# Three score banks in turn, one bank for the chunk work, and the V product moved by one slot

**Profiler page.** The page is one execution under the profiler, slowest core; times in us unless marked ns, Lnnn a source line. Parts: engine busy times, 40 slices in busy tenths (PEclk is TensorE's granted clock), DMA queues, the critical chain, the costliest instruction groups (busy, mean ns, idle before and its releaser), DMA issues.

```text
span 1705.8 us, 55706 instructions; the slowest of 8 cores (1686.0 to 1705.8 us)
## 1 busy us (share of the span) xinstructions
PE 1481.8 (87%) x23466; PEld 596.3 (35%) x23466; DVE 1266.0 (74%) x2567; ACT 1152.2 (68%) x2037; POOL 335.3 (20%) x380
## 2 busy tenths in 40 slices
PE   3799999998898998999989889989999988978399
PEld 1523333333333333333333333323333333222166
DVE  4688878887587787788887686877888875964243
ACT  2247777886686786788887677777788865957110
POOL 3301201221312221220130331032022232210000
PEclk9779999999899999999999999999999999989689
DMA  4220112122313122121132131131111242114220
GB/s 113 79 68 27 45 49 92 48 85 67 97 52 89 49 67 91 35 63 53 35 106 82 54 108 55 50 92 51 51 32 54 57 111 85 53 46 92 56 57 5
DMA packets 89212, 110.95 MB, mean 65 GB/s; under 512 B 35810, under 2 KB 61018, under 8 KB 88833
## 3 DMA queue, kind: packets, MB, share of 16 engines
q1 hardware_dynamic: 87233, 106.99, 21.9%
q10 hardware_dynamic: 1728, 0.39, 0.1%
HBM read 80.77 MB, written 25.97 MB: 63 GB/s over the span
## 4 chain that ended last, share of the span: by engine, by line
PE 48%; ACT 14%; issue 9%; DVE 9%; DMA 9%; SPq 6%; POOL 4%; ACTq 0%; POOLq 0%; DVEq 0%
PE score L1025 12%; ACT Pt L1275 12%; PE wsum L1036 12%; PE aux L959 5%; DVE mxs L1574 5%; PE aux L982 5%; DMA tq<-t_pad 5%; PE aux L1003 4%; PE score L1191 3%; POOL OPc L1835 3%; PE two L1015 2%; SPq L660 1%; SPq L666 1%; ACT late_img L1313 1%; PE aux L969 1%
## 5 line engine op out<-in xcount | busy, mean ns | idle before, releaser
L1574 DVE TENSOR_REDUCE mxs<-two 128x1 f32<-128x512 f32 x1536 | 1005.1, 683 | 285.3 <-PE two L1015 280.2
L1275 ACT ACTIVATE Pt<-score,escale 128x512 f32<-128x512 f32 x1536 | 972.7, 685 | 341.9 <-PE score L1025 334.6
L1025 PE MATMUL score<-Q,K 56*32 56x512 f16 x6144 | 554.4, 391 | 78.7 <-ACT Pt L1275 52.8
L1015 PE MATMUL two<-K,Q 54*32 54x512 f16 x6144 | 561.4, 395 | 17.7 <-DVE mxs L1574 17.5
L1036 PE MATMUL wsum<-Pt,Vh 128*32 128x256 f32 x6144 | 501.0, 398 | 41.6 <-POOL Vh L1817 38.7
L1025 PEld LDWEIGHTS score<-Q,K 56*32 56x32 f16 x6144 | 130.5, 89 | 474.9 <-ACT Pt L1275 371.2
L1036 PEld LDWEIGHTS wsum<-Pt,Vh 128*32 128x32 f32 x6144 | 122.3, 108 | 286.3 <-issue 240.6
L1015 PEld LDWEIGHTS two<-K,Q 54*32 54x32 f16 x6144 | 129.5, 89 | 52.4 <-DVE mxs L1574 51.1
L1817 POOL COPY Vh<-Vall 128x144 f32<-128x144 f32 x96 | 29.8, 316 | 590.9 <-PE wsum L1036 562.9
L959 PE MATMUL aux<-x_split,w_split 128*128 128x512 f32 (+1 forms) x322 | 120.1, 474 | 0.0
L1835 POOL TENSOR_TENSOR OPc<-OPc,Rb 120x396 f32<-120x396 f32 (+2 forms) x66 | 67.5, 1064 | 166.0 <-DMA tq<-t_pad 166.0
(11 more groups left out here) (194 smaller groups left out, 966.8 us busy)
## 6 DMA issues: line engine op xcount, KB each, us to landing
qkp<-parts SPq DMA_DIRECT2D x48, 256.0 KB, 2.2
o_pad<-On SPq DMA_DIRECT2D x384, 20.6 KB
blocks<-t_pad SPq DMA_DIRECT2D x112, 65.8 KB, 2.3
blocks<-t_pad SPq DMA_DIRECT2D x56, 131.5 KB, 2.8
Q<-qkp SPq DMA_DIRECT2D x96, 72.0 KB
K<-qkp SPq DMA_DIRECT2D x96, 72.0 KB
Rb<-rden_pad SPq DMA_DIRECT2D x36, 185.6 KB
blocks<-t_pad SPq DMA_DIRECT2D x28, 197.2 KB, 2.9
```

Of the source, the lines that this page charges most:

```text
L1015: last = mm(ring_bank(at)[32 * j:32 * j + 32, :], Q6[rows, b, i * P + 32 * j:i * P + 32 * j + 32], K6[rows, b, half * BANK:(half + 1) * BA ...
L1025: last = mm(score[half][32 * j:32 * j + 32, :], K6[rows, b, i * P + 32 * j:i * P + 32 * j + 32], Q6[rows, b, half * BANK:(half + 1) * BANK ...
L1275: act.activation(Pt[:, i % 4, half * BANK:(half + 1) * BANK], score[half][:, :], ACT.Exp, scale=escale[:, n // (SPLIT * HEADS):n // (SPLIT ...
L1574: dve.tensor_reduce(mxs[:, n % 2, half, i:i + 1], ring_bank(ring(n, e)), AX_X, ALU.max).then_inc(max_done, 1)
```

**Timings so far.**

- median of 3 executions: 1705.57 us (1705.17 to 1710.01)
- profiled execution: 1707.58 us
- its span, slowest core (of 1686.0 to 1705.8): 1705.8 us
- TensorE matmuls busy: 1481.8 us (87%)
- VectorE busy: 1266.0 us (74%)
- ScalarE busy: 1152.2 us (68%)
- GpSimd busy: 335.3 us (20%)
- 1536 row maxima on VectorE: 1005.1 us, 683 ns each
- 1536 exponentials on ScalarE: 972.7 us, 685 ns each
- mean granted TensorE clock, core 4: 0.949

**Computes.**

```python
for wr, br, wqkv, we, be in ((wr1, br1, wqkv1, we1, be1), (wr2, br2, wqkv2, we2, be2), (wr3, br3, wqkv3, we3, be3)):
    cols = unfold(t)                       # 288 x 4096
    cols_n = layernorm_cols(cols, ln_g, ln_b)
    cols = emha(cols_n, wr, br, wqkv, we, be) + cols
    t = fold(cols)
# emha: 8 heads of 18, the 4096 tokens in 4 spans of 1024
xr = jnp.einsum('bdn,ed->ben', x, wr) + br[None, :, None]
q, k, v = jnp.split(xr.transpose(0, 2, 1) @ wqkv.T, 3, axis=-1)
attn = jax.nn.softmax(jnp.einsum('bhsnd,bhsmd->bhsnm', q, k) * SCALE, axis=-1)
o = jnp.einsum('bhsnm,bhsmd->bhsnd', attn, v)
```

**Patch.** The scores of `p2` go round three banks, the chunk, fold and convolution work uses one bank in place of two. The V product comes two slots behind, between the two halves of a slot. The chunk's steps are laid out anew (they wait for the one bank to be emptied), and the slots of chunks, folds, weights, normalisation and the copy of V for the next head are moved to fit.

```diff
-CHUNK_SLOT = (178, 202, 234, 266, 298, 330, 362, 394)
+CHUNK_SLOT = (180, 207, 234, 266, 298, 330, 362, 394)
+BEGIN.update({3: 6, 4: 42, 5: 69, 6: 109})
-VALUE_SLOTS = (6, 7)
+VALUE_SLOTS = (5, 7)
+SPREAD_AT = 12
+QK_AT = (14, 15, 16, 18, 19, 20)
+REST_AT = 22
+V_AT = (28, 29, 25, 26)
+TAKE_AT = (30, 27)
+SCALE_AT = (17, 21, 24)
+SPLIT_AT = (18, 22, 25)
+RESIDUE_AT = (19, 23, 26)
+STORE_AT = (21, 24, 28)
-FOLD_SLOT = (165, 177, 229, 293)
-LOAD_SLOT = (142, 170, 206, 270)
+FOLD_SLOT = (169, 186, 240, 304)
+LAST_THIRD = 229
+LOAD_SLOT = (142, 173, 206, 270)
+NORM_SLOT = (147, 175, 211, 275)
-WEIGHT_SLOTS = (38, 40, 42, 44, 70, 72, 74, 76)
+WEIGHT_SLOTS = (37, 39, 41, 43, 100, 102, 104, 106)
...
-        score = [bank("score0"), bank("score1")]
+        score = [bank("score0"), bank("score1"), bank("score2")]
...
-        aux = [bank("aux0"), bank("aux1")]
+        aux = bank("aux")
...
         def pair(g):
-            return score if g < LEAD and g % 2 else aux
+            if g >= LEAD:
+                return aux, aux
+            return (score[0], score[1]) if g % 2 else (aux, score[2])
+        def score_bank(at):
+            return score[at % 3]
...
             def p2(n, i, half):
-                need(pe, exp_done, 2 * (KT * n + i) + half - 1)
+                at = 2 * (KT * n + i) + half
+                need(pe, exp_done, at - 2)
...
-                    last = mm(score[half][32 * j:32 * j + 32, :], K6[rows, b, i * P + 32 * j:i * P + 32 * j + 32],
+                    last = mm(score_bank(at)[32 * j:32 * j + 32, :], K6[rows, b, i * P + 32 * j:i * P + 32 * j + 32],
...
                     p2(n, i, half)
                     if ahead:
                         p1(n + AHEAD, i, half)
-                if slot:
-                    pv(*divmod(slot - 1, KT))
+                    if half == 0 and slot > 1:
+                        pv(*divmod(slot - 2, KT))
...
             def qkv(g, t, i):
...
-                        need(pe, vt_used, 2 * (g - (1 if g < LEAD else 0)))
-                        need(pe, new_ready, folded)
-                    if t == 1 and spread_in_aux:
-                        pe.wait_ge(rstd_done, g + 1)
+                        if g < LEAD:
+                            need(pe, vt_used, 2 * (g - 1))
+                        else:
+                            pe.wait_ge(rstd_done, g + 1)
+                    elif g >= LEAD:
+                        pe.wait_ge(qn_ready, 3 * g + 1)
...
-                if i == 1 and n:
+                if i == 2 and n:
                     take_o(n - 1)
...
-                if i == 4 and n + 1 < STEPS:
+                if i == 2 and n + 1 < STEPS:
                     values(n + 1)
...
-                    if slot == fold_load(p) + 2:
+                    if slot == LAYER_SLOTS * (p // SPLIT) + NORM_SLOT[p % SPLIT]:
                         normalise(p)
                         covered(p)
```

More of the change, by code:

```diff
@@ L136 @@
 OWN_NORM = STEPS - 2
-WEIGHT_SLOTS = (38, 40, 42, 44, 70, 72, 74, 76)
+WEIGHT_SLOTS = (37, 39, 41, 43, 100, 102, 104, 106)
 GAIN_SLOT = 8
[L142 to L145, removed]
+SCALE_SLOTS = (45, 111)
+BIAS_SLOTS = (108, 109, 110)
+BIAS_STORES = (112, 113, 114)
+LATE_SLOTS = range(116, 126)
 UNITS_SLOT = SLOTS - 150
@@ L156, in begun @@
 def begun(fold):
+    if fold == LAYERS * SPLIT - 2:
+        return LAYER_SLOTS * (LAYERS - 1) + LAST_THIRD
     return LAYER_SLOTS * (fold // SPLIT) + FOLD_SLOT[fold % SPLIT]
@@ L497, in pair, with value_bank @@
         def pair(g):
-            return score if g < LEAD and g % 2 else aux
+            if g >= LEAD:
+                return aux, aux
+            return (score[0], score[1]) if g % 2 else (aux, score[2])
+        def value_bank(g, j):
+            if g < LEAD - 1:
+                return pair(g)[j // 2], j % 2 * E
+            return aux, j % 2 * E
         def weight_bank(u, i):
-            return score[i % 2][:, :] if u == 0 else aux[0][:, :]
-        obank = [misc, aux[0]]
+            return score[i % 2][:, :] if u == 0 else aux[:, :]
+        obank = [misc, aux]
         gbank = [score[0][:, :], score[1][:, :]]
+        def score_bank(at):
+            return score[at % 3]
         def ring_bank(at):
@@ L784, in _ @@
                 for g, q in active(slot):
-                    if q in (17, 21, 24):
-                        store_part(g, (17, 21, 24).index(q))
+                    if q in STORE_AT:
+                        store_part(g, STORE_AT.index(q))
                 if slot == CONV_SLOT - 8:
@@ L840, in product @@
                     pe.wait_ge(wprep_out, 2 * u)
-                    pe.wait_ge(vt_used, 2 * (LEAD + u))
+                    pe.wait_ge(vt_used, 2 * (LEAD + (1 if u == 1 else 3)))
                 elif i == 2:
@@ L894, in fold_bias @@
                 for a in range(2):
-                    done = mm(aux[0][0:32, 0:9 * C], bv[:, u, a:a + 1].to_broadcast([FR, 32]),
+                    done = mm(aux[0:32, 0:9 * C], bv[:, u, a:a + 1].to_broadcast([FR, 32]),
                               we_s[u][:, a * 9 * C:(a + 1) * 9 * C], start=(a == 0), stop=(a == 1))
@@ L903, in _, with stats @@
                 mm(misc[:, i:i + 1], gn_mean[:, :], col[:, i:i + 1], start=True, stop=True).then_inc(gn_pe, 1)
-            def stats(g, bank):
+            def stats(g, bank, folded=0):
                 pe.wait_ge(sum_step, 4 * (g + 1))
@@ L911, in stats @@
                 else:
-                    need(pe, vt_used, 2 * g)
+                    pe.wait_ge(vt_used, 2 * g)
+                    need(pe, new_ready, folded)
+                    if g == LEAD + 1:
+                        pe.wait_ge(wprep_out, 4)
+                        pe.wait_ge(scale_step, 8 * (LAYERS - 1) - 5)
+                    if g == LEAD + 3:
+                        pe.wait_ge(bes_out, LAYERS)
+                        pe.wait_ge(scale_step, 8 * LAYERS - 5)
                 for i in range(2):
@@ L918, in stats, with spread_rstd @@
                 last.then_inc(stat_ready, 1)
-            def spread_rstd(g, bank):
+            def spread_rstd(g, bank, folded=0):
                 pe.wait_ge(pre_step, 13 * (g + 1))
                 need(pe, rstd_done, g)
+                need(pe, new_ready, folded)
                 for j in range(4):
@@ L937, in turn_rstd, with qkv @@
                 last.then_inc(rtok_ready, 1)
-            def qkv(g, t, i, folded, spread_in_aux=True):
+            def qkv(g, t, i):
                 if i == 0:
@@ L964, in qkv_rest @@
             def qkv_rest(g):
-                pe.wait_ge(qn_ready, 3 * g + 1)
+                pe.wait_ge(qn_ready, 3 * g + (1 if g < LEAD else 2))
                 for i in range(3):
@@ L974, in v_tokens @@
             def v_tokens(g, j):
-                if j % 2 == 0:
-                    pe.wait_ge(qn_ready, 3 * g + (3 if j == 0 else 2))
+                if g < LEAD - 1:
+                    if j % 2 == 0:
+                        pe.wait_ge(qn_ready, 3 * g + (3 if j == 0 else 2))
+                elif j == 0:
+                    pe.wait_ge(vt_used, 2 * g + 1)
+                elif j == 2:
+                    pe.wait_ge(qn_ready, 3 * g + 3)
                 w = wc[g // CHUNKS]
-                o = (j % 2) * E
+                bank, o = value_bank(g, j)
                 for a, b in PRODUCTS:
                     rows = slice(0, PART_ROWS[a])
-                    last = mm(pair(g)[j // 2][:, o:o + E], x_split[rows, g % 2, b, j * P:(j + 1) * P],
+                    last = mm(bank[:, o:o + E], x_split[rows, g % 2, b, j * P:(j + 1) * P],
                               w[rows, a, 0:E], start=(a + b == 0), stop=(b == PARTS - 1))
@@ L985, in v_tokens, with fold @@
                     last.then_inc(vt_ready, 1)
-            def fold(p, part, projected):
+            def fold(p, part, projected, started=0):
                 u, high = p // SPLIT, FOLD_HIGH[p % SPLIT]
@@ L994, in fold @@
                     pe.wait_ge(vt_used, 2 * projected)
+                    if started > projected:
+                        pe.wait_ge(pre_step, 13 * projected + 1)
                     need(pe, new_ready, p)
@@ L1002, in fold @@
                         y = 4 * j + 2 - i
-                        last = mm(aux[0][32 * j:32 * j + 32, 0:high * IMG], wes[u][0:rows, m * C:m * C + C],
+                        last = mm(aux[32 * j:32 * j + 32, 0:high * IMG], wes[u][0:rows, m * C:m * C + C],
                                   OPc[0:rows, a, y:y + high, x:x + IMG], start=(m == 0), stop=(m == 11))
@@ L1064, in convolve @@
                         y = (4 * gh + j) * ROWS + i
-                        last = mm(aux[gh][32 * j:32 * j + 32, :], cw[:, i * 32:(i + 1) * 32],
+                        last = mm(aux[32 * j:32 * j + 32, :], cw[:, i * 32:(i + 1) * 32],
                                   conv_t[0:TQ, y:y + ROWS, :].rearrange("p y x -> p (y x)"), start=(i == 0), stop=(i == 2))
@@ L1071, in queries_keys @@
                     for i in range(3):
-                        qkv(g, t, i, 0, spread_in_aux=False)
```

(47 more changed lines are left out.)

**Forecast.** The prediction took ScalarE and the hand-over of two score banks to bound slots without chunk or fold work, TensorE the others. 1706 - 128 saved + 28 given back made about 1606 us, range 1555 to 1665.

**Outcome.** New time over old: 1.0082, so slower.

The changed kernel takes 1722.41 us (median of 5, 1717.96 to 1735.74) against 1705.57 us before; the ratio is 1.0082 with a 95% interval of 1.0051 to 1.0114, so it is slower by 0.8%.

A forecast was written before the change was run, and what follows sets the result against it.

The forecast's parts named there:

- Step 1: Slots without chunk or fold work: two-bank hand-over makes them 1.70 us; at 1.40 us, 428 slots save 128 us.
- Step 2: In the slots, a third score bank lets TensorE run further ahead; V product between halves stops delaying next slot's first score.
- Step 3: Slots with a projection, V tokens, statistics or fold part, about 340 of 768, stay bound by TensorE at about 2.06 us.
- Step 4: Chunk operations showing in light slots and transfers with less time cost an estimated 28 us; prologue and tail unchanged.
- The way to end slower: One chunk bank's hand-over waits, 137 us over 21 chunks, and outrun transfers between layers: 1715 us or more; slower 0.09.

**Why the prediction was wrong.**

The prediction was 1606 us, 100 us faster, 128 us won in slots without chunk or fold work less 28 us of give-backs; measured were 17 us slower (1722.41 against 1705.57, ratio 1.0082).

**The main cause is the place of the V product between the two halves of a slot.** Put back behind both halves, with everything else of the change kept, the kernel took 1649.29 us, ratio 0.9651 to the kernel before. Put between the halves and two slots behind in the otherwise unchanged kernel, it took 1786.5 us, ratio 1.0454. Either way the price is 4.5%, about 75 us, and that eats the 3.5% which the rest of the change gains. It is not the same everywhere: with two score banks in the new layout the place costs 2.6% (ratios 1.0117 and 0.9861).

**How it costs.** A score pair is the eight score matmuls of one half of a slot. TensorE starts a score pair 0.22 us after another pair, but 0.33 before a V product, and needs 0.57 from V product to pair where fold matmuls follow in 0.46. Each change between the score form (56 rows by 32 columns) and the form of V product and fold (128 or 121 by 32) costs about 0.11 us. A slot with a fold part runs pair, pair, V product, fold with the product last, two such changes; with it between the halves it runs pair, V product, pair, fold, four changes; two more are 0.22 us. That slot took 2.43 to 2.44 us with the product last and 2.69 to 2.70 with it between, in the old layout and the new. In a light slot nothing is lost, since the second pair of one slot and the first pair of the next stand together: where nothing waits TensorE takes 1.12 us for it in both orders. The Trainium skill, "TensorEngine Tiling (Array Packing)", section "Key Properties", states that a change of tiling mode, not of the tile alone, drains TensorE. By that rule the changes of form are what is paid for, and the trace agrees with a price at each change: 0.11 us each, and none of it between V product and fold, which both take 128 (or 121) rows by 32 columns.

Scores are float16 and the V product is float32, so the change of type is a rival. Rows of the kernel with the product last speak against it, from one slot with a projection to Q and K (L987) and the start of the next:

```profile
354.60 0.40 PE L1061 MATMUL score<-Q,K 56*32 56x512 f16 x4
...
355.16 0.64 PE L1072 MATMUL wsum<-Pt,Vh 128*32 128x256 f32 x8
355.73 0.97 PE L987 MATMUL aux<-x_split,w_split 128*128 128x512 f32 x3
356.63 0.40 PE L1061 MATMUL score<-Q,K 56*32 56x512 f16 x4
...
357.18 0.64 PE L1072 MATMUL wsum<-Pt,Vh 128*32 128x256 f32 x8
357.64 0.22 PE L1080 MATMUL two<-identb,cparts 128*16 128x128 f16 x1
```

A float16 matmul of 128 rows starts 0.46 us after the V product, with no price for the type; the float32 projection, of 128 by 128, starts 0.57 us after it, so a change to that form costs 0.11 us too. A slot with such a projection therefore has three changes with the product last and four with it between. The same projection slot in the changed kernel:

```profile
363.36 0.40 PE L1061 MATMUL score<-Q,K 56*32 56x512 f16 x4
...
363.69 0.64 PE L1072 MATMUL wsum<-Pt,Vh 128*32 128x256 f32 x8
364.26 0.40 PE L1061 MATMUL score<-Q,K 56*32 56x512 f16 x4
...
364.60 0.97 PE L987 MATMUL aux<-x_split,w_split 128*128 128x512 f32 x3
365.50 0.40 PE L1061 MATMUL score<-Q,K 56*32 56x512 f16 x4
```

It takes 2.14 us, and 2.03 with the product last: one change more, 0.11 us.

The sum of it is an estimate from rows: 44 fold parts x 0.25 us = 11 us; and six steady periods of 32 slots with one chunk each (from slots 266, 298, 330, 522, 554 and 586, median of the cores) take 58.7 us in the mean with the product between and 56.7 with it last, so 21 chunks x 2.0 = 42 us. The count of changes gives nearly that: ten of a chunk's slots hold a projection and have one more, three have two more, about 10 x 0.11 + 3 x 0.25 = 1.9 us. The 11 and the 42 are 53 of the 62 us by which the mean core of the profiled executions differs (1701.7 and 1639.8 us). What is left goes with the clock: the cores of the changed kernel stand 196 us at 1.2 GHz, those with the product last 167. As 1.2 GHz is half of 2.4, these 30 us can account for at most 15 of the 62 (an estimate). The time at 1.2 GHz is also longer with the product between in the two other pairs of kernels (158 and 145 us with two banks, 228 and 166 in the old layout), but why the clock fell more often was not tested.

**Step 1, a plain slot takes 1.70 us because the hand-over of two banks bounds it: misread, the first error.** In the slot from 304.01 to 305.71 ScalarE also copied V out of its bank for a chunk, a row of the same timeline of the kernel before that the prediction had passed over:

```profile
304.43 0.65 ACT L1266 ACTIVATE Vall<-aux,rtok 128x144 f32<-128x144 f32 x2
```

The two exponentials start at 303.27, the copy at 304.43 and the next exponential at 304.95, without a gap: ScalarE was in work for 1.68 of the slot's 1.70 us. So the slot was not plain, and TensorE's waits there were in the main waits for a busy ScalarE and not the price of a hand-over. And 94 exponentials in 80 us were no plain stretch but the mean of a chunk period with slots of 1.3 to 2.9 us. A truly light slot took 1.37 us before and 1.24 after, 0.13 us in place of 0.30; and only 294 of the 768 slots took under 1.6 us before (median of the cores), not 428.

**Step 2, the third bank and the V product in the middle both help: half wrong.** The third bank helps, but clearly so only with the product last: without it that kernel takes 1687.8 us in place of 1649.29 (ratios 0.9861 and 0.9651, 2.2%). With the product between the halves it is 1.0117 against 1.0082. Two slots of distance measured 0.8% better than one (ratios 0.9651 and 0.9726), but the intervals overlap a little, so that gain is hardly shown. The product in the middle has the wrong sign. Its supposed gain, that it no longer stands before the next slot's first score, showed nowhere: the place between the halves lost time with three banks and with two, and in the old layout.

**Step 3, slots bound by TensorE stay at 2.06 us: wrong, the step that decides.** The prediction gave the new order no price. The same rows that gave 1.13 us for the attention held it; they were added up as a sum that does not depend on the order. Measured with the product between and last: 2.69 and 2.43 us for a slot with a fold part, 2.14 and 2.03 for one with a projection of three matmuls.

**Step 4, 28 us of give-backs and an unchanged prologue and tail.** The 28 us were a guess, and no run measures them by themselves. The prologue went from 103.3 to 102.1 us and the tail from 133.2 to 134.2, as said. The transfers between layers did bite: the two stretches of 64 slots are 7.9 and 9.5 us longer in the changed kernel. With the product last they are only 1.0 and 3.6 us longer than before, so they are at most a small cause beside the main one; ScalarE's waits for the stored rows of a layer are the same in both (33.5 and 34.5 us on the slowest core, 13.9 before).

**The way to end slower** that was named, waits for the one chunk bank and outrun transfers, gave 1715 us, near what was measured, for the wrong reason: with the one chunk bank kept and the product last the kernel is 3.5% faster than before.

**The clock as a cause by itself falls.** Within the changed kernel it goes with the spans (view of the cores):

```profile
core 1: 1685.0 us, clock 0.954
...
core 4: 1720.6 us, clock 0.934
```

But the kernel with two banks and the product between the halves had the highest clocks of the three, 158 us at 1.2 GHz in the mean, and its mean core took 1717.3 us, longer than that of the changed kernel (196 us, 1701.7) and of the one before (166 us, 1696.9).

**What to carry to other kernels.**

A matmul between two others has a price that depends on its neighbours: take it from start to start in the trace, and when an order is changed, count the changes of form in each kind of slot, the full ones first. Before a wait is put down to a hand-over, look at what else the releasing engine did in those microseconds; a stretch named "plain" should be checked for helpers' rows. When a change has several parts, the one line that only moves work deserves its own run: here it hid a gain of 3.5%.

**What the runs showed of the hardware.**

- A change between matmuls of 56 x 32 and of 128 x 32 costs TensorE about 0.11 us at the 2.4 GHz level, although no engine is waited for: 0.22 against 0.33, and 0.46 against 0.57. A change from 128 x 32 to 128 x 128 costs the same (0.57), a change from float32 to float16 at the same 128 rows nothing (0.46).
- At the 1.2 GHz level these matmuls take longer in the same rows: a score of 0.40 us is 0.62. In the changed kernel TensorE stood at that level for 30 us on end just before its slots end, while it was busy nearly all the time (window from 1560 to 1590 us; PE busy, PEld, DVE, ACT, POOL, clock, DMA share, GB/s):

```profile
1560.00:1590.00 30.00, 29.31 (x224) 5.25 (x220) 5.05 (x7) 16.18 (x26) 0.81 (x1) 0.50 0.26 71
```

In the last 64 slots the eight cores of the changed kernel stood at 1.2 GHz for between 0 us (core 1) and 37 us (core 4), those of the kernel before for 10 to 14 us each, and those with the product last for 0 on all but one. These slots took 101.7, 105.7 and 89.5 us in the mean. What made the clock fall there on seven of the changed kernel's cores and not on one was not found.
